# Adding and normalising the first expert stage's results inside the attention's block

## The diff under test

The block `layernorm` goes, and the last part of the first expert stage with it (loads, additions, statistics). The attention's block does this work, batch by batch: batch 0 is added and normalised ahead of the first projections, with batch 1's additions and moments behind it; the rest stands between the first pair's maxima. The normalised rows are made by ScalarE (scale and shift) where VectorE made them. The loads go into buffers of the exponentials. The odd ones of the first pair's maxima use the PSUM pair `sc[1]` and semaphores of their own. The first V is projected from `xh` and `xl` and not from their copies. The addition of the bias to `resid` on GpSimd waits for the last normalised rows.

```diff
-def layernorm(nc, g):
...
 def attention(nc, g, wq, wk, wv, wo, bo, S, routes):
...
+        back_rows = [[Pr[2 * s + k][:].rearrange("p a (t d) -> p (a t) d", d=D) for k in range(2)] for s in range(2)]
+        xn = [Pr[4][:, s, :].rearrange("p (t d) -> p t d", d=D) for s in range(2)]
+        xT = [sc[0][:, s, :] for s in range(2)]
...
# sync
+            results(0)
             weights(0)
             sp.dma_start(raw_v, wv.rearrange("d h c -> d (h c)")).then_inc(wv_loaded, 16)
-            batch_x(slice(0, S))
+            results(1)
             sp.dma_start(bias[:], bo.partition_broadcast(P)).then_inc(bias_loaded, 16)
             for a in range(2):
                 sp.dma_start(wo_sb[a * C:(a + 1) * C, :, :],
...
+            for q in range(2, B):
+                sp.wait_ge(summed, 3 * (q - 2) + 2)
+                results(q)
+            sp.wait_ge(xl_ready, S // CH)
             batch_x(slice(0, S))
...
# gpsimd
             pool.wait_ge(bias_loaded, 16)
+            pool.wait_ge(xn_ready, G)
             nc.gpsimd.tensor_tensor(g.resid[:], g.resid[:], bias[:].unsqueeze(1).to_broadcast([P, T, D]),
...
# vector, behind the memsets and the split of wv
+            def add_results(q):
+                at = slice(q * ST, (q + 1) * ST)
+                dve.wait_ge(got[q % 2], 32 * (q // 2 + 1))
+                for k in range(2):
+                    nc.vector.tensor_tensor(g.resid[:, at, :], g.resid[:, at, :], back_rows[q % 2][k], ALU.add).then_inc(summed, 1)
+                    dve.wait_ge(summed, 3 * q + k + 1)
+            def moments_of(q):
+                row_stats(nc, g, q * ST, ST).then_inc(summed, 1)
...
+            add_results(0)
+            moments_of(0)
+            scales_of(0)
+            add_results(1)
+            moments_of(1)
+            low_columns(0)
+            low_columns(1)
             low(None, "K0", 0)
             low(None, "K1", 0)
+            scales_of(1)
             low(None, "Q1", 0)
             low(None, "Q0", 0)
-            for i in range(NMAX):
-                maximum(None, i)
+            maximum(None, 0)
+            maximum(None, 1)
+            low_columns(2)
+            maximum(None, 2)
+            maximum(None, 3)
+            low_columns(3)
+            add_results(2)
+            maximum(None, 4)
+            moments_of(2)
+            maximum(None, 5)
+            scales_of(2)
+            maximum(None, 6)
+            add_results(3)
+            maximum(None, 7)
+            moments_of(3)
+            maximum(None, 8)
+            scales_of(3)
+            low_columns(4)
+            maximum(None, 9)
+            low_columns(5)
+            maximum(None, 10)
+            maximum(None, 11)
+            low_columns(6)
+            low_columns(7)
             low(None, "K0", 1, "next K0")
...
# scalar
+            def normal_rows(q):
+                act.wait_ge(rstd_done, 2 * (q * QT // ST + 1))
+                if q >= 2:
+                    act.wait_ge(xT_ready, q - 1)
+                for j in range(QT):
+                    t = q * QT + j
+                    last = nc.scalar.activation(xn[q % 2][:, j, :], g.resid[:, t, :], ACT.Identity,
+                                                bias=shift[:, t:t + 1], scale=rstd[:, t:t + 1])
+                last.then_inc(xn_ready, 1)
...
+            take_values(None, 0, 1)
+            deviations(2)
+            normal_rows(4)
+            deviations(3)
+            nc.scalar.preload_act_table_set("natural_log_exp_and_others")
+            normal_rows(5)
             max_rows(None, 0, 1)
+            high_columns(4)
+            high_columns(5)
+            normal_rows(6)
+            normal_rows(7)
+            high_columns(6)
+            high_columns(7)
...
# tensor
+            to_columns(0)
+            to_columns(1)
+            pe.wait_ge(xl_ready, 2)
             project_K(None, 0, 0)
...
```

More of the change, by code:

```diff
@@ L276, in sparse_moe @@
-def sparse_moe(nc, g, first, wg, weights, routes, stats_too):
+def sparse_moe(nc, g, first, wg, weights, routes, final):
     with ExitStack() as st:
@@ L343, in sparse_moe @@
         returned = [c.sem(f"ret{s}") for s in range(4)]
-        got = [c.sem(f"got{s}") for s in range(2)]
+        if final:
+            done = c.sem("done")
+            got = [c.sem(f"got{s}") for s in range(2)]
         (h_ready, silu_ready, low_ready, y_ready, ysb_ready, tp_ready, tp_free, xin_ready, xhi_ready, xlo_ready,
-         resid_ready, done) = (
+         resid_ready) = (
             c.sem(x) for x in ("h_r", "silu_r", "low_r", "y_r", "ysb_r", "tp_r", "tp_f", "xin_r", "xhi_r", "xlo_r",
-                               "res_r", "done"))
+                               "res_r"))
         order = [N - 1, *range(N - 1)]
@@ L433, in _ @@
                 sp.wait_ge(returned[s], 16 * GT * len(range(s, NR, 4)))
[L434 to L441, removed]
+            if final:
+                for q in range(4):
+                    if q >= 2:
+                        sp.wait_ge(done, q - 1)
+                    for k in range(2):
+                        r0 = k * routes.tokens + q * RC * P
+                        sp.dma_start(back_rows[q % 2][k], R[r0:r0 + RC * P, :].rearrange("(t p) d -> p t d", p=P)
+                                     ).then_inc(got[q % 2], 16)
         @block.gpsimd
@@ L641, in _ @@
             take_back(NJ - 1)
[L643 to L653, removed]
+            if final:
+                for q in range(4):
+                    at = slice(q * RC, (q + 1) * RC)
+                    dve.wait_ge(got[q % 2], 32 * (q // 2 + 1))
+                    dve.wait_ge(tp_free, G)
+                    tt(g.resid[:, at, :], g.resid[:, at, :], back_rows[q % 2][0], ALU.add).then_inc(resid_ready, 1)
+                    dve.wait_ge(resid_ready, 2 * q + 1)
+                    tt(g.resid[:, at, :], g.resid[:, at, :], back_rows[q % 2][1], ALU.add).then_inc(resid_ready, 1)
+                    dve.wait_ge(resid_ready, 2 * q + 2)
+                    give(dve, done)
         @block.scalar
@@ L820, in _, with attention @@
             back(NJ - 1)
-def attention(nc, g, wq, wk, wv, wo, bo, S, stats_too):
+def attention(nc, g, wq, wk, wv, wo, bo, S, routes):
     with ExitStack() as st:
@@ L854, in attention @@
         raw_v = Pr[NPR - 1][:].rearrange("p a b -> p (a b)")
+        back_rows = [[Pr[2 * s + k][:].rearrange("p a (t d) -> p (a t) d", d=D) for k in range(2)] for s in range(2)]
+        xn = [Pr[4][:, s, :].rearrange("p (t d) -> p t d", d=D) for s in range(2)]
+        moments, std, rstd, shift = (c.sb(x, s) for x, s in (("moments", [P, T, 2]), ("std", [P, T]), ("rstd", [P, T]),
+                                                              ("shift", [P, T])))
+        G = T // QT
         sc = [c.ps(f"sc{s}", [P, 2, CH]) for s in range(2)]
+        xT = [sc[0][:, s, :] for s in range(2)]
         wide = c.ps("wide", [P, 2, CH])
@@ L890, in attention @@
         WIDE = ("Q1", "Q0", *range(NMAX), "O", "K0", "K1")
-        FIRST_WIDE = ("K0", "K1", "Q1", "Q0", *range(NMAX), "next K0", "next K1")
+        FIRST_WIDE = ("K0", "K1", "Q1", "Q0", *range(0, NMAX, 2), "next K0", "next K1")
         HI = ("Q1", "Q0", "K0", "K1")
@@ L913, in batch_of @@
             return (u // NP) % B
+        (summed, moments_done, std_done, rstd_done, xn_ready, xT_ready, xh_ready, xl_ready, odd_ready, odd_free) = (
+            c.sem(x) for x in ("sum", "mom", "std", "rstd", "xn_r", "xT_r", "xh_r", "xl_r", "odd_r", "odd_f"))
+        got = [c.sem(f"got{s}") for s in range(2)]
         block = st.enter_context(nc.Block())
@@ L929, in batch_x, with results @@
                 sp.dma_start(f32(xbl[:]), f32(g.xl[:, at])).then_inc(xb_ready, 16)
+            def results(q):
+                for k in range(2):
+                    r0 = k * routes.tokens + q * S
+                    sp.dma_start(back_rows[q % 2][k], routes.results[r0:r0 + S, :].rearrange("(t p) d -> p t d", p=P)
+                                 ).then_inc(got[q % 2], 16)
+            results(0)
             weights(0)
             sp.dma_start(raw_v, wv.rearrange("d h c -> d (h c)")).then_inc(wv_loaded, 16)
-            batch_x(slice(0, S))
+            results(1)
             sp.dma_start(bias[:], bo.partition_broadcast(P)).then_inc(bias_loaded, 16)
@@ L937, in _ @@
                              wo.rearrange("c (p two) d -> two c p d", two=2)[a]).then_inc(wv_loaded, 16)
[L938 to L943, removed]
+            sp.wait_ge(w_free, 1)
+            weights(1)
+            for q in range(2, B):
+                sp.wait_ge(summed, 3 * (q - 2) + 2)
+                results(q)
+            sp.wait_ge(xl_ready, S // CH)
             batch_x(slice(0, S))
+            sp.wait_ge(w_free, 2)
+            weights(2)
+            sp.wait_ge(xl_ready, G)
             with sp.Fori(0, B) as b:
@@ L956, in _ @@
             sp.wait_ge(w_loaded, 32 * (B * NP + 3))
-            sp.wait_ge(xb_ready, 32 * (B * NP + 2))
+            sp.wait_ge(xb_ready, 32 * (B * NP + 1))
```

(152 more changed lines are left out.)

## The program it belongs to

```python
x = x + 0.5 * moe(layernorm(x))     # 8 experts, 2 per row, plus a shared one
x = x + attention(layernorm(x))     # 16 heads of 64, causal
x = x + 0.5 * moe(layernorm(x))
def layernorm(x): return (x - mean(x)) / sqrt(var(x) + 1e-5)
```

## Baseline

| | us |
|---|---|
| median of 3 runs | 2053.92 (2051.9 to 2056.3) |
| profiled execution | 2054.33, span 2052.2 |
| PE / DVE / ACT / POOL busy | 1670.1 / 1075.8 / 937.3 / 1086.4 |
| last quarter's statistics end, timeline | 395.83 |
| layernorm block's last `xl` ends | 414.71 |
| first exponential of the loop starts | 464.19 |
| granted clock, mean, whole span | 0.924 |
| granted clock, 370 to 410 and 420 to 460 | 0.50 |

### Its profile

The page is one execution under the profiler, slowest core; times in us unless marked ns, Lnnn a source line. Parts: engine busy times, 40 slices in busy tenths (PEclk is TensorE's granted clock), DMA queues, the critical chain, the costliest instruction groups (busy, mean ns, idle before and its releaser), DMA issues. The chain is left out here.

```text
span 2052.2 us, 34466 instructions
## 1 busy us (share of the span) xinstructions
PE 1670.1 (81%) x11952; PEld 1127.2 (55%) x11952; DVE 1075.8 (52%) x1589; ACT 937.3 (46%) x1488; POOL 1086.4 (53%) x811
## 2 busy tenths in 40 slices
PE   4636888159999999999999999999999977748881
PEld 3534666035565565665555655655656646536660
DVE  4723655545545555555555555565555554525552
ACT  3524665014444444444444454444444445536660
POOL 5672544126656556556556566565565532735452
PEclk9977999559999999999999999999999986979996
DMA  9943664320010000100100100101001012125654
GB/s 290 252 149 97 200 180 149 82 71 27 24 43 26 36 30 26 43 23 26 43 23 26 43 26 23 43 26 43 23 26 43 23 44 74 51 93 172 188 177 127
DMA packets 102706, 159.70 MB, mean 78 GB/s; under 512 B 20580, under 2 KB 79337, under 8 KB 94464
## 3 DMA queue, kind: packets, MB, share of 16 engines
q1 hardware_dynamic: 92672, 142.13, 21.7%
q0 software_dynamic: 9984, 16.96, 2.4%
HBM read 82.59 MB, written 44.38 MB: 62 GB/s over the span
## 5 line engine op out<-in xcount | busy, mean ns | idle before, releaser
L994 POOL TENSOR_TENSOR pacc<-pacc,Pr 128x768 f32<-128x768 f32 (+3 forms) x320 | 548.2, 1713 | 255.7 <-ACT Pr L1160 240.5
L1160 ACT ACTIVATE Pr<-sc 128x1024 f32<-128x1024 f32 (+3 forms) x386 | 309.4, 810 | 325.0 <-PE sc L1311 325.0
L1030 DVE TENSOR_REDUCE halves<-wide 128x2 f32<-128x1024 f32 (+3 forms) x264 | 270.3, 1024 | 208.4 <-PE wide L1283 142.3
L491 POOL DMA_INDIRECT expert_rows<-yall,ring x184 | 188.2, 1023 | 223.8 <-DVE yall L619 178.2
L1324 PE MATMUL zp<-Pr,Vs 128*64 128x512 f32 (+3 forms) x1536 | 290.1, 498 | 0.0
L586 DVE TENSOR_TENSOR act_l<-act_f,act_h 128x512 fp32r<-128x512 f32 x248 | 176.8, 715 | 190.8 <-ACT act_f L684 190.8
L43 POOL TENSOR_TENSOR pacc<-Pr,ones_g 128x1024 f32<-128x1024 f32 x64 | 121.2, 1893 | 259.4 <-ACT Pr L1160 259.4
L1278 PE MATMUL wide<-KH,QH 64*128 64x512 f32 (+3 forms) x792 | 170.3, 427 | 59.7 <-DVE halves L1030 53.0
L683 ACT ACTIVATE act_h<-bank,wslot 128x512 fp32r<-128x512 f32 x184 | 128.8, 700 | 123.8 <-PE bank L765 123.6
L1278 PEld LDWEIGHTS wide<-KH,QH 64*128 64x128 f32 x792 | 75.1, 186 | 182.7 <-DVE halves L1030 111.8
L485 POOL DMA_INDIRECT sorted_rows<-rows,slot_i x128 | 127.5, 996 | 83.5 <-DVE expert_i L580 45.1
(11 more groups left out here) (185 smaller groups left out, 3572.7 us busy)
## 6 DMA issues: line engine op xcount, KB each, us to landing
wslot<-split_weights SPq DMA_DIRECT2D x47, 1026.5 KB, 6.5
xbh<-xh_g SPq DMA_DIRECT2D x34, 512.0 KB, 2.9
xbl<-xl_g SPq DMA_DIRECT2D x34, 512.0 KB, 3.6
sorted_rows<-ring SPq DMA_DIRECT2D x8, 1495.0 KB, 15.6
ring<-sorted_rows SPq DMA_DIRECT2D x46, 260.0 KB, 2.8
split_weights<-wslot SPq DMA_DIRECT2D x9, 1024.0 KB, 7.9
rows<-expert_rows SPq DMA_DIRECT2D x16, 512.0 KB, 5.7
yall<-in_L_ffn_W SPq DMA_DIRECT2D x16, 256.0 KB, 8.4
```

Of the source, the lines that this page charges most:

```text
L491: nc.gpsimd.indirect_dma_start(R[:], bass.IndirectOffsetOnAxis(ap=to, axis=0), yrows[r % 4][:, j, :], None, bounds_check=routes.K * routes ...
L994: nc.gpsimd.tensor_tensor(old, old, new, ALU.add).then_inc(padd_ready, 1)
L1030: nc.vector.tensor_reduce(out, wide[:, :, 0:w], AX_X, ALU.max, negate=True).then_inc(wide_free, 1)
L1160: nc.scalar.activation(Pr[s % NPR][:, :, 0:w], sc[s % 2][:, :, 0:w], ACT.Exp, scale=SCALE).then_inc(p_ready, 1)
```

## Timing with the edit

New time over old: 0.9935, so faster.

The kernel takes 2041.18 us (median of 5 runs, 2035.74 to 2047.92) against 2053.92 before (5 runs, 2049.99 to 2057.18): a ratio of 0.9935, 95% interval 0.9914 to 0.9956, 12.7 us less.

What follows compares the result with a forecast made beforehand. A chain of short steps, with no engine working through, bounds the 91.9 us before the loop's first exponential; that moves from 464.2 to near 452, a gain of 12 us, giving 2042 us, range 2035 to 2049.

Steps and rivals of the forecast that it cites:

- what it listed as removed: Before the loop's first exponential: two block seams, the layernorm block, first copies of xh and xl, 7.85 us of VectorE waiting.
- That the stretch before the loop decides, and the loop stays: From expert-row loads to first exponential, 91.9 us: what it loses the kernel loses; the PE-busy loop behind is unchanged.
- GpSimd's addition of the bias: Bias addition on GpSimd, 8.9 us: slips towards the loop, but slack there and six buffers between absorb it.
- Interleaved, VectorE bounds the maxima: From first maximum near 414: maxima 11.7, low halves 3.9, two batches at 5.6; 27 us, 33 with waits.
- The seam: Block boundaries before the attention loop: two counted as removed, no size given.
- The steps behind it: From result-row loads to first exponential: first addition near 391, first maximum near 414, maxima done 447 to 448, exponential near 452.
- The wait for the output weights: VectorE's old 7.85 us wait goes; V split before first addition, behind 14 us of transfers and some 2 of latency.
- The way to the other side: Interleaved maxima expose each batch's chain, GpSimd's late addition delays the first round: some 16 us, giving 2058; slower 0.04.

## Review

### Why the prediction was right

**The outcome and its main cause.** The kernel takes 0.9935 of the time before (2041.18 us; 2042 was predicted, in 2035 to 2049). The gain lies in the stretch from the last scatter of the first expert stage to the first exponential of the attention's loop, which went from 93.15 to 81.06 us. The main cause is that VectorE no longer waits for PE between the first pair's maxima: these waits went from 13.7 to 1.1 us. Two parts of the change do this, and either takes most of the waits away: other work between the maxima (what is left to do for batches 1 to 3), and a second PSUM pair, the buffer between PE and VectorE, for the odd maxima. With all batches done ahead of the first projection, so that nothing stands between the maxima, the kernel takes 0.9964 of the time before; with one PSUM pair for all maxima 0.9948; but with both undone the waits are 13.3 us again and the kernel takes 1.0016: no gain is left, though the blocks stay joined and the rows stay on ScalarE. The prediction had this gain in its sum (it put 27 us of work with some waits, 33 us in all, where the twelve maxima alone had taken 23.5) but did not name it as the cause; what it listed as removed, the seams, the layernorm block, a copy and a wait, gains nothing on balance without it. The Trainium skill, in "PSUM — Partial Sum Buffer", section "Summary: rules for kernel authors", advises reading PSUM in another bank than the one that matmuls write. The traces agree with its use (with nothing between the maxima 13.3 us of waits with one pair, 5.3 with two) and add that other work for the reader does as much (4.1 with one pair).

**That the stretch before the loop decides, and the loop stays: right.** From the first exponential to the last output addition it is 1217.5 us against 1217.8. GpSimd's addition of the bias did slip, to 449.97 to 458.96 us, and its first sum of the loop had to follow at once; the loop's length shows no cost.

**Interleaved, VectorE bounds the maxima: right.** The prediction gave 33 us from the first maximum to the end of the last low half, 27 of them work of VectorE. It was 30.25 us, 24.5 of them work and 5.4 waits for ScalarE's high halves of x.

**The seam: wrong by 7.9 us.** A seam is the end of one block and the start of the next. The prediction counted two as removed and let the result rows be loaded at once behind the last scatter, as before. One seam goes, but the other, between the expert stage and the attention, moves ahead of these loads. It cost 9.16 us from the last scatter to the first load, where the load in the old place came 1.26 us behind it. Before, the loads, additions and statistics stood ahead of the seam: GpSimd had been idle for 25 us when the others reached it, and it took 0.4 us. With 1 MB of extra loads waited for inside the expert block the gap stayed at 9.15, so it runs beside the sync engine's work. What holds it stays open.

**The steps behind it: each counted a little too long, 7.8 us together.** From the first load to the first addition the prediction had 18.7 us, and 16.75 were measured; from there to the first projection of K 13 and 12.1; from that to the first maximum 10 and 9.7; from there to VectorE's last low half 33.5 and 30.25; from that to the first exponential 4.5 and 3.1, since the next projection of K runs beside the last low halves. These surpluses cancel the seam, so the stretch, 452 - 371.04 = 81.0 us as predicted, met 81.06. That the total came out right to 0.1 us is luck: two errors cancelled, and by either alone it would have been some 8 us off, at or beyond the edge of the range.

**The wait for the output weights: priced rightly at its new place, and counted wrongly as removed.** The prediction said that the old wait of 7.85 us goes, and in the next sentence put the split of the V weights in front of the first addition, some 16 us of transfers behind the first load. Its sum goes by the second: 14.6 us were measured from the first load to the split. But the wait does not go: it is 11.0 us and stands ahead of everything. With the split moved behind the low halves of K the stretch fell by 12.4 us (some 1.2 of it a higher granted clock in the Q projection) and the kernel to 0.9892 of the time before. So in the place that the change gave it, the wait held back about as much as the change brought: the stretch shrinks by 24.5 us with the split later and by 12.1 as it stands. Most of the wait was for weights that the split does not use: the V weights had landed at about 391.2, and the split waited until 398.09 for the output weights, counted by the same semaphore.

**The way to the other side** (16 us of exposed chains, 2058 us) did not happen with the interleaved order; the kernel lost its gain, at 1.0016, only where all batches went ahead of the maxima and all maxima used one PSUM pair.

### What to carry to other kernels

When two engines pass one buffer back and forth, count the waits at that place first; other work for the waiting engine and a second buffer are substitutes, so test them together as well as alone before either is called worthless or essential. When a phase is moved across a block's end, ask what ran beside that end in the old place and whether anything still does in the new one. When work is put behind an existing wait, the wait's price moves with it: the split of weights that V needs only later held up everything behind it. Look also at what such a wait counts: here it counted two loads that the work behind it does not read.

### What the runs showed of the hardware

A block's end right behind GpSimd's indirect DMAs cost 9.14 to 9.16 us from the end of the last issue, in six traces, while loads of the scattered rows could be issued 1.25 to 1.31 us behind it within a block. With GpSimd idle for 25 us, a block's end took 0.4 us.

The Trainium skill, "Perfetto Trace Analysis", section "DMA Instruction — SWDGE (GPSIMD)", says that such a row ends when the descriptors have been made and not when the data has moved. The traces agree that the row's end is not the end of the matter, but the data is at most 1.25 us of the 9.15; what the other 7.9 are is left open here.

PE's granted clock differs between executions of the same instructions: with the same K projection ahead of it the Q projection ran at 0.50 (1.2 GHz) after the change and at 1.0 (2.4 GHz) with one PSUM pair and with the V weights split later, and a matmul of 512 columns took 0.63 us at the one and 0.39 at the other.
